# Reordering the first chunks of a state-space layer with a ternary FFN: moment rows in two groups, normalisation ahead of row evictions, transposes of chunks 2 and 3 later

## The chip, the cores and the metric

The kernel runs on the 8 cores of one Trainium2 chip. Each core takes one of the 8 batch rows (2048 tokens of 1024 channels) and all the weights; the cores exchange nothing. The time is that of the slowest core on the device, in microseconds.

## What is computed

The reference, cut to its core (biases, the layer norms' gains and the residuals are kept in the kernel too):

```
xn = layernorm(x)                                   # over 1024 channels
# branch 1: normalise once more, then a diagonal state-space scan over t
u  = layernorm(xn) * ln_gamma + ln_beta
dA = exp(-exp(log_A) * dt);  dB = B_param * dt      # [1024, 64]
h  = dA * h + dB * u[t]                             # scan over 2048 steps
y  = sum_n(C_param * h) + D_param * u[t]
y  = y @ W_out.T + b_out;    attn = xn + y
# branch 2: FFN with weights rounded to -1, 0, 1
ffn = gelu(xn @ ternary(W1).T + b1) @ ternary(W2).T + b2
out = x + attn + ffn
```

## The kernel before

The scan isn't run step by step. The state's decay is expanded around one constant in powers, so that the 64 states of a channel shrink to six "moments" (sums over the states of C times B times a power of the decay's deviation). A chunk is 128 tokens, and there are 16. For each chunk the part inside the chunk is a product with fixed triangular matrices (`PP`, made from `PF`), one for each of four powers and one for the D term: `ssm_local`, 40 matmuls. What comes from earlier chunks goes through a small running state (`S`, 21 columns per 128 channels, fed by `chunk_Q`, scaled into `Va`, transposed, evicted to `VTs`): `ssm_state`, 8 matmuls. Then `wout` multiplies with W_out. Beside this, the chunk loop transposes the normalised input into `xT` for the FFN, and ScalarE sums the absolute values of W1 for the rounding threshold. After the loop come four blocks of the first FFN product (`mm1`, L993) and of the second (`mm2`, L1012).

Each engine has an instruction list written by hand; semaphores tie them. An instruction that waits holds everything behind it on its engine. The change touches the head and the first two chunks:

- **Head, TensorE.** `moment(k)` (L926) sums the power row `wk[k]`, made by VectorE, over the states, six times, all into one PSUM region, `pQ[:, 512:1024]`. VectorE multiplies eight of the twelve sums with the gain (`mrg`, L692). `bc_pair` (L843) spreads a row of `mrg` over 128 partitions into `pY` or `pW` in turn; ScalarE evicts it as `gm[k]` (`gm_evict`, L481). The D row's `gm[4]` needs no moments and is made first. `moment_columns` (L935) turns the evicted sums (`mrow`, L553) into columns, from which VectorE makes the state's factors (L734 to L742).
- **Head, ScalarE and VectorE.** The layer norms' statistics come in pairs of chunks: `stats` and `aggregate` on VectorE, `sqrt1` on ScalarE, `finish_pair` on VectorE (L645 to L655), `sqrt2` on ScalarE, `finish_pair2` on VectorE (L660). `normalise(c)` (L499) makes `xn`, `make_u(c)` (L708 to L714) the five products with `gm`, and the scaled `cQsb` and `PP`; it releases `ssm_local(c)`. `make_V(c)` (L720 to L726) updates the state and releases `transpose_V(c)`.
- **Chunks.** In chunk c, TensorE runs `chunk_Q(c)`, `ssm_local(c)` (L884), `ssm_state(c)` (L891), `transpose_x(c+2)` (L853), `transpose_V(c+1)` (L872) and `wout(c-1)` (L908). SyncE's queue loads x (each load waits for the normalisation that frees its buffer) and W1.

## Time and profile before

| | us |
|---|---|
| median of 3 runs | 597.78 (597.02 to 626.84) |
| the profiled execution, whole | 596.93 |
| its span, slowest core (6) | 595.0 |
| spans of the 8 cores | 593.6 to 595.0 |
| TensorE busy | 576.2 (97%) |
| VectorE busy | 268.7 |
| ScalarE busy | 232.4 |

The span runs from the first to the last instruction of the slowest core; the rest of an execution's time (here 1.9 us) lies around it. A row of a timeline gives the start, the length, the engine, the line, what is written and read, how many instructions are merged in it, and in brackets the idle time ahead of it with what ended it.

### The profile page before, as it was taken

The page shows a single profiled execution, that of the slowest core. Times are in us where ns is not written, and L with a number is a line of the kernel's source. Part 1 is how long each engine was busy: PE and PEld are TensorE (multiplying, and loading weights), DVE is VectorE, ACT ScalarE, POOL GpSimd, SP SyncE. Part 2 cuts the span into 40 slices and gives each one's busy share as a digit, 9 for nine tenths or more (in the row PEclk, how much of TensorE's full clock was granted, in tenths as well). Part 3 has the DMA queues.
Part 4 walks back from the last instruction along what each step waited for, and adds up shares of the span by engine and source line. Part 5 has one row for each costly group of instructions (what it writes and reads, how often), then busy time and mean ns, then how long its engine had stood idle before and what let it go on. Part 6 is the DMA issues. An engine that isn't in the chain of part 4 may idle for free.

```text
span 595.0 us, 9011 instructions; the slowest of 8 cores (593.6 to 595.0 us)
## 1 busy us (share of the span) xinstructions
PE 576.2 (97%) x3450; PEld 294.5 (49%) x3450; DVE 268.7 (45%) x437; ACT 232.4 (39%) x301; POOL 19.2 (3%) x34
## 2 busy tenths in 40 slices
PE   5779999999999999999999999999999999999998
PEld 1467776776444444444444444444444444444445
DVE  6777888864999200000099861132222322222232
ACT  3659999996443777775334344000000000000000
POOL 6000000001000000000000000000000000000000
PEclk9779999999999999999999999999999999999999
DMA  8998989778688455660109971033333333333331
GB/s 199 198 283 284 296 258 316 265 238 286 230 324 268 145 208 213 211 213 0 66 25 307 307 213 80 3 134 114 112 129 137 116 106 107 107 106 107 106 109 69
DMA packets 21769, 104.02 MB, mean 175 GB/s; under 512 B 2998, under 2 KB 3382, under 8 KB 14816
## 3 DMA queue, kind: packets, MB, share of 16 engines
q1 hardware_dynamic: 18148, 92.10, 48.2%
q0 software_dynamic: 3280, 11.27, 6.4%
q8 instruction: 28, 0.46, 0.4%
q10 hardware_dynamic: 300, 0.09, 0.1%
q14 instruction: 13, 0.11, 0.1%
HBM read 89.04 MB, written 16.78 MB: 178 GB/s over the span
## 4 chain that ended last, share of the span: by engine, by line
PE 93%; DVE 2%; issue 2%; ACT 1%; DMA 1%; DVEq 1%; SPq 0%; ACTq 0%
PE pQ L1012 10%; PE pQ L993 9%; PE pY L1012 9%; PE pY L993 9%; PE pW L1012 9%; PE pX L993 9%; PE pW L993 9%; PE pX L1012 9%; PE pW L908 8%; PE pY L884 6%; PE pQ L926 1%; PE pY L891 1%; DMA lBC_s<-abc 1%; PE pX L853 1%; PE pQ L872 1%
## 5 line engine op out<-in xcount | busy, mean ns | idle before, releaser
L1012 PE MATMUL pQ<-w2q,h 128*128 128x512 fp8e4 (+1 forms) x288 | 59.6, 367 | 0.0
L993 PE MATMUL pQ<-xT,w1q 128*128 128x512 bf16 x256 | 57.9, 379 | 0.6 <-DVE w1q L783 0.6
L993 PE MATMUL pY<-xT,w1q 128*128 128x512 bf16 x256 | 57.9, 379 | 0.0
L993 PE MATMUL pW<-xT,w1q 128*128 128x512 bf16 x256 | 57.9, 379 | 0.0
L993 PE MATMUL pX<-xT,w1q 128*128 128x512 bf16 x256 | 57.9, 379 | 0.0
L1012 PE MATMUL pY<-w2q,h 128*128 128x512 fp8e4 x256 | 55.9, 379 | 0.0
L1012 PE MATMUL pW<-w2q,h 128*128 128x512 fp8e4 x256 | 55.9, 379 | 0.0
L908 PE MATMUL pW<-woT,yT 128*128 128x512 bf16 x240 | 54.2, 379 | 0.3 <-ACT yws L548 0.3
L1012 PE MATMUL pX<-w2q,h 128*128 128x512 fp8e4 (+1 forms) x256 | 52.5, 366 | 0.0
L708 DVE TENSOR_TENSOR u<-xn,gm 128x1024 bf16<-128x1024 bf16 x80 | 49.5, 683 | 0.2 <-ACT xn L499 0.2
L1012 PEld LDWEIGHTS pQ<-w2q,h 128*128 128x128 bf16 x288 | 28.1, 97 | 30.7
L884 PE MATMUL pY<-PP,u 128*128 128x128 bf16 x640 | 42.3, 230 | 0.0
L993 PEld LDWEIGHTS pQ<-xT,w1q 128*128 128x128 fp8e4 x256 | 25.0, 98 | 31.0 <-issue 1.1
L1012 PEld LDWEIGHTS pY<-w2q,h 128*128 128x128 bf16 x256 | 25.1, 98 | 30.2
L1012 PEld LDWEIGHTS pW<-w2q,h 128*128 128x128 bf16 x256 | 25.1, 98 | 30.2
L993 PEld LDWEIGHTS pX<-xT,w1q 128*128 128x128 fp8e4 x256 | 25.1, 98 | 30.2
L993 PEld LDWEIGHTS pY<-xT,w1q 128*128 128x128 fp8e4 x256 | 25.0, 98 | 30.2
L993 PEld LDWEIGHTS pW<-xT,w1q 128*128 128x128 fp8e4 x256 | 25.0, 98 | 30.2
L884 PEld LDWEIGHTS pY<-PP,u 128*128 128x128 bf16 x640 | 39.8, 104 | 0.3
L1012 PEld LDWEIGHTS pX<-w2q,h 128*128 128x128 bf16 x256 | 25.1, 98 | 27.0
L908 PEld LDWEIGHTS pW<-woT,yT 128*128 128x128 bf16 x240 | 22.7, 98 | 25.4 <-issue 0.5
L802 DVE TENSOR_REDUCE tot<-ab 128x1 f32<-128x16 f32 x1 | 0.2, 170 | 76.5 <-ACT junk L602 76.5
(132 smaller groups left out, 587.5 us busy)
## 6 DMA issues: line engine op xcount, KB each, us to landing
kr<-w SPq DMA_DIRECT2D x20, 1024.0 KB, 5.8
p<-w SPq DMA_DIRECT2D x13, 1024.0 KB, 7.1
g<-w SPq DMA_DIRECT2D x9, 1024.0 KB, 9.5
gx<-x SPq DMA_DIRECT2D x16, 512.0 KB, 6.7
scr_yw<-yws POOLq DMA_DIRECT2D x16, 512.0 KB, 8.3
xr<-x SPq DMA_DIRECT2D x16, 512.0 KB, 5.9
yr<-scr_yw SPq DMA_DIRECT2D x16, 512.0 KB, 6.7
out<-osb SPq DMA_DIRECT2D x15, 512.0 KB, 3.1
```

The lines of the kernel that those rows point to most:

```text
L708: dv.tensor_tensor(u[c % 2][k][:, :], xn[c % 4][:, :], gm[k][:, :], ALU.mult)
L802: dv.tensor_reduce(tot[:, 1:2], ab2[:, :], AX.X, ALU.add).then_inc(s_tot2, 1)
L853: inst = te.transpose(xbank[c % 2][:, b * 128:(b + 1) * 128], xn[c % 4][:, b * 128:(b + 1) * 128], cID[:, :])
L872: inst = te.transpose(vbank[:, i * 128:(i + 1) * 128], Va[c % 2][:, i * 128:(i + 1) * 128], cID[:, :])
L884: te.matmul(pY[:, bs], u[c % 2][k][:, bs], PP[c % 2][:, k * 128:(k + 1) * 128], start=(k == 0 and b == 4 * hb), stop=False)
L891: inst = te.matmul(pY[:, b * 128:(b + 1) * 128], VTs[c % 2][:, (b // 2) * 128:(b // 2 + 1) * 128], wv[b % 2][:, c * 128:(c + 1) * 128], st ...
L908: inst = te.matmul(pO[i][:, hf * 512:(hf + 1) * 512], yT[i % 2][:, b * 128:(b + 1) * 128], woT[:, q:q + 512], start=(b == 0), stop=(b == 7))
L926: inst = te.matmul(pQ[0:NMR, 512:1024], cC[:, k * NMR:(k + 1) * NMR], wk[k][:, :], start=(k == 0), stop=(k == NKX - 1))
L993: inst = te.matmul(pA[n % 8], w1q8[:, f * 1024 + k * 128:f * 1024 + (k + 1) * 128], x3[:, k, :, :], start=(k == 0), stop=(k == 7))
L1012: inst = te.matmul(out_psum(e, n, cs), h[b][:, f * BT + tk * 128:f * BT + (tk + 1) * 128], w2q8[:, f * 1024 + cs.start:f * 1024 + cs.stop] ...
```

## The change

Seven edits, in the head and in the first two chunks:

- The six moments are summed in two groups: 0 to 3 into `pQ[:, 512:1024]` as before, 4 and 5 into `pQ[:, 0:512]`, after the first two broadcasts. Each group has its own eviction (`mrow[0]`, `mrow[1]`), and `moment_columns` adds them with two matmuls where one stood. VectorE makes powers 4 and 5 after `mrg` and the first `finish_pair`.
- The D term leads `K_ORDER`, and `make_u` makes `cQsb` and `PP` ahead of the five products.
- ScalarE takes the square roots and the normalisation of chunk 0 ahead of the second row eviction.
- `keep_clock(n)`: 52 matmuls of 128 columns in the head whose results nobody reads.
- The state's factors (`state_factors`) come after `make_u(0)`; `make_V(1)` comes ahead of the statistics of chunks 2 and 3.
- TensorE runs `ssm_local(0)` ahead of `transpose_V(0)`, `transpose_x(1)` and `chunk_Q(0)`, and `transpose_x(2)` and `transpose_x(3)` both come after `ssm_state(1)`.
- On ScalarE `yT_evict(0)`, `VT_evict(1)` and `normalise(3)` come out of the loop, and the loop's first pass is then `yT_evict(1)`, `xT_evict(2)`, `xT_evict(3)`, `sqrt1(2)`, `VT_evict(2)`.

```
-K_ORDER = [0, 1, NU] + list(range(2, NU))
+K_ORDER = [NU] + list(range(NU))
...
                 gm_evict(0)
-                ac.wait_ge(s_mrg, 1)
-                ac.activation(mrow[0:NMR, :], pQ[0:NMR, 512:1024], AF.Copy, bias=0.0,
+                sqrt1(0)
+                normalise(0)
+                sqrt2(0)
+                gm_evict(1)
+                gm_evict(2)
+                ac.activation(mrow[0][0:NMR, :], pQ[0:NMR, 512:1024], AF.Copy, bias=0.0,
                               scale=1.0).then_inc(s_mev, 1)
-                gm_evict(1)
-                sqrt1(0)
-                gm_evict(2)
-                normalise(0)
                 gm_evict(3)
+                ac.wait_ge(s_mrow, 2)
+                ac.activation(mrow[1][0:NMR, :], pQ[0:NMR, 0:512], AF.Copy, bias=0.0,
+                              scale=1.0).then_inc(s_mev, 1)
                 gm_evict(4)
-                sqrt2(0)
                 normalise(1)
                 xT_evict(0)
                 VT_evict(0)
                 xT_evict(1)
+                yT_evict(0)
+                VT_evict(1)
                 sqrt1(1)
                 normalise(2)
                 sqrt2(1)
-                for c in range(M):
+                normalise(3)
+                for c in range(1, M):
                     yT_evict(c)
+                    if c == 1:
+                        xT_evict(2)
                     if c + 2 < M:
                         xT_evict(c + 2)
+                    if c == 1:
+                        sqrt1(2)
...
                 finish_pair(0)
+                power(4)
+                dv.drain()
+                power(5)
...
                 make_u(0)
+                state_factors()
                 make_u(1)
+                make_V(1)
                 stats(2)
                 stats(3)
...
+                def keep_clock(n):
+                    for _ in range(n):
+                        te.matmul(pX[:, 512:640], cID[:, :], cID[:, :], start=True, stop=True)
+
                 te.wait_ge(d_cC, 16)
-                for k in range(NKX):
+                for k in range(NU):
                     moment(k)
                 te.wait_ge(s_exp, 2)
+                te.wait_ge(d_cid, 16)
                 te.wait_ge(d_sel, 16)
+                keep_clock(8)
                 te.wait_ge(s_mrg, 1)
                 bc_pair(pY, 0)
                 te.wait_ge(s_gm, 1)
                 bc_pair(pW, 1)
-                moment_columns()
+                for k in range(NU, NKX):
+                    moment(k)
+                keep_clock(8)
+                transpose_x(0)
+                keep_clock(8)
                 te.wait_ge(s_gm, 2)
                 bc_pair(pY, 2)
+                keep_clock(8)
                 te.wait_ge(s_gm, 3)
                 bc_pair(pW, 3)
-                te.wait_ge(d_cid, 16)
-                transpose_x(0)
-                transpose_V(0)
-                transpose_x(1)
-                chunk_Q(0)
+                keep_clock(12)
+                moment_columns()
+                keep_clock(8)
                 te.wait_ge(s_gm, NU + 1)
                 te.wait_ge(d_we, 32)
                 for c in range(M):
                     if c >= 1 and c + 1 < M:
                         chunk_Q(c)
                     ssm_local(c)
+                    if c == 0:
+                        transpose_V(0)
+                        transpose_x(1)
+                        chunk_Q(0)
                     ssm_state(c)
-                    if c + 2 < M:
+                    if c == 1:
+                        transpose_x(2)
+                    if c >= 1 and c + 2 < M:
                         transpose_x(c + 2)
                     if c + 1 < M:
                         transpose_V(c + 1)
                     if c >= 1:
                         wout(c - 1)
```

The first place is TensorE's list in the head, from the fourth moment on. In these rows `wk_`, `xn_` and `Va_` with different numbers are different buffers, `sel` is the selector of `bc_pair`, and `pX<-cIDb` alone is `keep_clock`. Before:

```order
L926 MATMUL pQ<-wk_123,cCs 12x512
L926 MATMUL pQ<-wk_124,cCs 12x512
L926 MATMUL pQ<-wk_125,cCs 12x512
L843 MATMUL pY<-mrg,sel_126 128x512 x2
L843 MATMUL pW<-mrg,sel_126 128x512 x2
L935 MATMUL pQ<-cCs,mrow 128x12 x4
L843 MATMUL pY<-mrg,sel_126 128x512 x2
L843 MATMUL pW<-mrg,sel_126 128x512 x2
L853 MATMUL pX<-cIDb,xn_81 128x128 x8
```

And now:

```order
L940 MATMUL pQ<-wk_124,cCs 12x512
L957 MATMUL pX<-cIDb 128x128 x8
L856 MATMUL pY<-mrg,sel_127 128x512 x2
L856 MATMUL pW<-mrg,sel_127 128x512 x2
L940 MATMUL pQ<-wk_125,cCs 12x512
L940 MATMUL pQ<-wk_126,cCs 12x512
L957 MATMUL pX<-cIDb 128x128 x8
L866 MATMUL pX<-cIDb,xn_81 128x128 x8
L957 MATMUL pX<-cIDb 128x128 x8
L856 MATMUL pY<-mrg,sel_127 128x512 x2
L957 MATMUL pX<-cIDb 128x128 x8
L856 MATMUL pW<-mrg,sel_127 128x512 x2
```

Two moments, one transpose group and three groups of `keep_clock` now stand between the second and the third broadcast; the moment columns have moved behind the fourth.

The second place is ScalarE's list, as the difference of the two kernels, from the second row eviction on (`gm_88` is the eviction of the first broadcast, `gm_91` of the last, `xn_81` and `xn_82` the normalised chunks 0 and 1).

```order
+L486 ACTIVATE sd<-mv,cst 128x2
+L499 ACTIVATE xn_81<-gx_101,sb,rstd 128x1024
+L492 ACTIVATE sd_151<-y_150,cst 128x2
 L481 ACTIVATE gm_88<-pY 128x1024
-L486 ACTIVATE sd<-mv,cst 128x2
 L481 ACTIVATE gm_89<-pW 128x1024
-L499 ACTIVATE xn_81<-gx_101,sb,rstd 128x1024
+L557 ACTIVATE mrowA<-pQ 12x512
 L481 ACTIVATE gm_90<-pY 128x1024
+L561 ACTIVATE mrowB<-pQ 12x512
 L481 ACTIVATE gm_91<-pW 128x1024
```

The two square roots and the normalisation stand ahead of all four broadcasts' evictions, and the evictions of the moment sums stand among the last ones.

The third place is ScalarE's list at chunk 1, from the normalisation of chunk 2 (`xn_83`) to the `VTs` of chunk 2 (`VTs_93`). Before:

```order
L499 ACTIVATE xn_83<-gx_103,sb,rstd 128x1024
L492 ACTIVATE sd_150<-y_149,cst 128x2
L541 ACTIVATE yT_85<-pY 128x1024
L509 ACTIVATE xT<-pX 128x1024
L516 ACTIVATE VTs_94<-pQ 128x512
L499 ACTIVATE xn_84<-gx_104,sb,rstd 128x1024
L486 ACTIVATE sd<-mv,cst 128x2
L541 ACTIVATE yT_86<-pY 128x1024
```

And now:

```order
L499 ACTIVATE xn_83<-gx_103,sb,rstd 128x1024
L492 ACTIVATE sd_151<-y_150,cst 128x2
L499 ACTIVATE xn_84<-gx_104,sb,rstd 128x1024
L541 ACTIVATE yT_86<-pY 128x1024
L509 ACTIVATE xT<-pX 128x1024 x2
L486 ACTIVATE sd<-mv,cst 128x2
L516 ACTIVATE VTs_93<-pQ 128x512
```

Between `xn_84` (chunk 3) and the square root of the third pair (L486) there was nothing; now three evictions of 128x1024 stand there.

## Rows read from the trace of the kernel before

**Rows 1.** The page: busy time, and clock granted over 40 slices.
```profile
PE 576.2 (97%) x3450; PEld 294.5 (49%) x3450; DVE 268.7 (45%) x437; ACT 232.4 (39%) x301; POOL 19.2 (3%) x34
...
PEclk9779999999999999999999999999999999999999
```

**Rows 2.** Timeline of TensorE (PE), core 6, 0 to 75 us.
```profile
18.32 0.59 PE L843 MATMUL pY<-mrg,sel 8*128 8x512 bf16 x2 [1.00 <-DVE mrg L692]
...
19.18 0.95 PE L935 MATMUL pQ<-cCs,mrow 12*128 12x12 f32 x8
...
27.03 4.43 PE L884 MATMUL pY<-PP,u 128*128 128x128 bf16 x40
...
35.68 1.01 PE L853 MATMUL pX<-cIDb,xn 128*128 128x128 bf16 x8 [3.78 <-ACT xn L499]
...
37.67 4.24 PE L884 MATMUL pY<-PP,u 128*128 128x128 bf16 x40
...
42.64 0.39 PE L872 MATMUL pQ<-cIDb,Va 128*128 128x128 bf16 x4
42.86 3.62 PE L908 MATMUL pW<-woT,yT 128*128 128x512 bf16 x16
...
46.52 2.39 PE L884 MATMUL pY<-PP,u 128*128 128x128 bf16 x40
```

**Rows 3.** Timeline of VectorE (DVE), core 6, 0 to 75 us.
```profile
17.50 0.68 DVE L692 TENSOR_TENSOR mrg<-pQ,gh 8x512 bf16<-8x512 f32 x1 [1.15 <-PE pQ L926]
20.31 0.17 DVE L645 RECIPROCAL rstd<-sd 128x2 f32<-128x2 f32 x1 [2.14 <-ACT sd L486]
...
21.14 0.23 DVE L734 TENSOR_TENSOR Va<-pQ,pars 128x48 bf16<-128x48 f32 x1
...
21.70 0.66 DVE L742 TENSOR_TENSOR mst<-pQ,pars 128x8 f32<-128x8 f32 x6
...
26.46 3.09 DVE L708 TENSOR_TENSOR u<-xn,gm 128x1024 bf16<-128x1024 bf16 x5
...
30.07 0.69 DVE L628 BATCH_NORM_STATS2 bns<-gx 128x6 f32<-128x512 f32 x1
...
36.70 0.69 DVE L628 BATCH_NORM_STATS2 bns<-gx 128x6 f32<-128x512 f32 x1
...
40.01 0.17 DVE L645 RECIPROCAL rstd<-sd 128x2 f32<-128x2 f32 x1 [0.49 <-ACT sd L486]
...
41.44 3.09 DVE L708 TENSOR_TENSOR u<-xn,gm 128x1024 bf16<-128x1024 bf16 x5
```

**Rows 4.** Timeline of ScalarE (ACT), core 6, 0 to 75 us.
```profile
22.26 1.00 ACT L481 ACTIVATE gm<-pY 128x1024 bf16<-128x1024 f32 x1
23.17 1.01 ACT L481 ACTIVATE gm<-pW 128x1024 bf16<-128x1024 f32 x1
...
34.19 1.24 ACT L499 ACTIVATE xn<-gx,sb,rstd 128x1024 bf16<-128x1024 f32 x1 [0.90 <-DVE y L653]
```

**Rows 5.** TensorE's weight loads (PEld) of moments 2, 3 and 4, core 6.
```profile
13.08 0.14 PEld L926 LDWEIGHTS pQ<-wk,cCs 128*12 128x12 f32 x1 [0.71 <-issue]
13.93 0.14 PEld L926 LDWEIGHTS pQ<-wk,cCs 128*12 128x12 f32 x1 [0.71 <-issue]
...
14.96 0.09 PEld L926 LDWEIGHTS pQ<-wk,cCs 128*12 128x12 f32 x1 [0.34 <-issue]
15.39 0.09 PEld L926 LDWEIGHTS pQ<-wk,cCs 128*12 128x12 f32 x1 [0.34 <-issue]
```

**Rows 6.** Stretches of core 6: busy us of each engine, PEclk, DMA share, GB/s.
```profile
34.00:35.00 1.00, 0.00 (x0) 0.00 (x0) 0.17 (x2) 0.81 (x1) 0.00 (x0) 0.87 0.81 274
...
41.00:42.00 1.00, 1.00 (x16) 1.00 (x14) 0.84 (x3) 0.00 (x0) 0.00 (x0) 0.71 1.14 279
```

**Rows 7.** TensorE's timeline on core 5, then the stretch in which its clock rose.
```profile
36.87 4.43 PE L884 MATMUL pY<-PP,u 128*128 128x128 bf16 x40
...
42.00:43.00 1.00, 1.00 (x15) 0.89 (x13) 1.00 (x2) 0.75 (x1) 0.00 (x0) 0.85 1.13 303
```

**Rows 8.** The same product, `ssm_local(1)`, in TensorE's timeline on core 0.
```profile
37.40 2.96 PE L884 MATMUL pY<-PP,u 128*128 128x128 bf16 x40
```

More of the change, by code:

```diff
@@ L181, in build_nc @@
     lG = at("lG", 512, F32, a_W2Q + 8192)
-    mrow = at("mrow", 512, F32, a_W2Q + 10240)
+    mrow = [at("mrowA", 512, F32, a_W2Q + 10240), at("mrowB", 512, F32, a_W2Q + 27648)]
     rD = at("rD", 512, BF16, a_XT + 4096)
@@ L683, in _ @@
                 stats(0)
-                dv.drain()
-                power(4)
                 stats(1)
                 dv.drain()
-                power(5)
                 aggregate(0)
@@ L699, in _, with state_factors @@
                 q3 = pQ[:, 0:8 * NR].rearrange("p (b r) -> p b r", r=NR)
+                def state_factors():
+                    mom = pQ[:, 512:512 + 8 * NKX].rearrange("p (k b) -> p k b", b=8)
+                    dv.wait_ge(s_mom, 1)
+                    dv.wait_ge(d_par, 16)
+                    dv.wait_ge(s_zero, 1)
+                    for i in range(2):
+                        dv.tensor_tensor(
+                            v3[i][:, :, NR:NR + NKX],
+                            mom.rearrange("p k b -> p b k"),
+                            bet8.unsqueeze(2).to_broadcast([128, 8, NKX]), ALU.mult)
+                        dv.tensor_tensor(v3[i][:, :, NR + NKX:NR + NKX + 1],
+                                         D8.unsqueeze(2), bet8.unsqueeze(2), ALU.mult)
+                    for k in range(NKX):
+                        r0 = k * (k + 1) // 2
+                        inst = dv.tensor_tensor(
+                            m3[:, :, r0:r0 + k + 1],
+                            mom[:, k, :].unsqueeze(2).to_broadcast([128, 8, k + 1]),
+                            gam8.unsqueeze(2).to_broadcast([128, 8, k + 1]), ALU.mult)
+                    inst.then_inc(s_vm, 1)
                 def make_u(c):
@@ L713, in make_u @@
                                      rstd2[:, c:c + 1], None, ALU.mult)
-                    dv.tensor_scalar(PP[c % 2][:, :], PF[:, :], rstd2[:, c:c + 1], None,
-                                     ALU.mult).then_inc(s_u, 1)
+                    dv.tensor_scalar(PP[c % 2][:, :], PF[:, :], rstd2[:, c:c + 1], None, ALU.mult)
+                    for k in K_ORDER:
+                        if c == 0:
+                            dv.wait_ge(s_gm, BC_ORDER.index(k) + 1)
+                        inst = dv.tensor_tensor(u[c % 2][k][:, :], xn[c % 4][:, :], gm[k][:, :],
+                                                ALU.mult)
+                    inst.then_inc(s_u, 1)
                 def make_V(c):
@@ L885, in ssm_local @@
                                           PP[c % 2][:, k * 128:(k + 1) * 128],
-                                          start=(k == 0 and b == 4 * hb), stop=False)
+                                          start=(k == K_ORDER[0] and b == 4 * hb), stop=False)
                 def ssm_state(c):
@@ L924, in moment @@
                 def moment(k):
+                    o = 512 if k < NU else 0
                     te.wait_ge(s_w, k + 1)
-                    inst = te.matmul(pQ[0:NMR, 512:1024], cC[:, k * NMR:(k + 1) * NMR],
-                                     wk[k][:, :], start=(k == 0), stop=(k == NKX - 1))
-                    if k == NKX - 1:
+                    inst = te.matmul(pQ[0:NMR, o:o + 512], cC[:, k * NMR:(k + 1) * NMR], wk[k][:, :],
+                                     start=(k in (0, NU)), stop=(k in (NU - 1, NKX - 1)))
+                    if k in (NU - 1, NKX - 1):
                         inst.then_inc(s_mrow, 1)
                 def moment_columns():
-                    te.wait_ge(s_mev, 1)
-                    mom = pQ[:, 0:8 * NKX].rearrange("p (k h j) -> p j k h", h=2, j=4)
+                    te.wait_ge(s_mev, 2)
+                    mom = pQ[:, 512:512 + 8 * NKX].rearrange("p (k h j) -> p j k h", h=2, j=4)
                     for j in range(4):
-                        inst = te.matmul(mom[:, j, :, :], mrow[0:NMR, j * 128:(j + 1) * 128],
-                                         cC[0:NMR, NKX * NMR:CW], start=True, stop=True)
+                        for i in range(2):
+                            inst = te.matmul(mom[:, j, :, :],
+                                             mrow[i][0:NMR, j * 128:(j + 1) * 128],
+                                             cC[0:NMR, NKX * NMR:CW], start=(i == 0), stop=(i == 1))
                     inst.then_inc(s_mom, 1)
+                def keep_clock(n):
+                    for _ in range(n):
+                        te.matmul(pX[:, 512:640], cID[:, :], cID[:, :], start=True, stop=True)
                 te.wait_ge(d_cC, 16)
-                for k in range(NKX):
+                for k in range(NU):
                     moment(k)
                 te.wait_ge(s_exp, 2)
+                te.wait_ge(d_cid, 16)
                 te.wait_ge(d_sel, 16)
+                keep_clock(8)
                 te.wait_ge(s_mrg, 1)
```

29 lines of the change are left out of this document (4 added, 25 removed).

## The prediction

> **What bounds the kernel now.** I read the page first. TensorE is busy for 576.2 of the 595.0 us, and its granted clock is below full only in the second and third slice of 40 [rows 1]. So from about 45 us on the end is set by TensorE's own work, which the change leaves as it is. What can move the time is the moment at which the steady chunk loop gets going. I take as the mark the start of `ssm_local(2)`: 46.52 us on core 6, the slowest [rows 2]. An edit that moves the mark moves the end by as much; one that doesn't is worth nothing, however much earlier something else happens.
>
> Next I read the timelines of the three engines on core 6 up to the mark. Backwards from it: `wout(0)` starts at 42.86, behind `transpose_V(2)` at 42.64 [rows 2]. VectorE had finished the factors for that transpose when it went on to the products of chunk 2 at 41.44 [rows 3]; TensorE was simply later, since `ssm_local(1)` took 4.24 us where the same 40 matmuls take 2.39 at the mark [rows 2]. The clock row says why: with TensorE idle for 3.78 us before 35.68 [rows 2] the granted clock went from 1.00 to 0.50 (mean 0.87 in the stretch 34 to 35) and came back only at about 41.6 (mean 0.71 in the stretch 41 to 42) [rows 6]; that is 1.2 instead of 2.4 GHz. And the idle time itself ended with the normalisation of chunk 2, at 34.19 [rows 4], which hangs on statistics that VectorE began at 30.07, after `make_u(1)` [rows 3]. So two things made the mark: VectorE's chain (make_u(1), statistics, the factors of chunk 2), good for a `transpose_V(2)` at about 41.6, and one us of half-clock work on top.
>
> A caution on the clock: the moments at the very start are recorded at 1.00, but their weight loads stand 0.85 us apart up to 13.93 and 0.43 apart from 14.96 on [rows 5]. TensorE was slow there too, and the record doesn't say so.
>
> **The change, step by step (core 6).**
>
> *Product `mrg`.* It waits for TensorE, 1.15 us at 17.50 [rows 3]. Now it needs four moments, not six. A moment is two matmuls; the load at 15.39 is the ninth of twelve [rows 5], so moment 3 ends there, and with 0.35 us for the matmul's tail and the hand-over `mrg` starts at 15.75, 1.75 earlier. `finish_pair(0)` follows directly, since its square root no longer waits for an eviction: reciprocal at 16.4 instead of 20.31 [rows 3].
>
> *ScalarE.* `finish_pair` takes 0.7 to the value that releases ScalarE (20.31 to 21.14 with its last step [rows 3]): 17.1. Then `normalise(0)` and a square root, 1.14 and 0.19 apart from their followers (the first is 1.24 long [rows 4]): 18.5. Evictions follow 0.91 apart (22.26, 23.17 [rows 4]): `gm(0)` 18.5, `gm(1)` 19.4, `mrowA` 20.3, ready for the third broadcast at 20.8.
>
> *TensorE.* Broadcasts 0 and 1 at 16.6 to 17.4 (0.43 a matmul, from two in 0.59 [rows 2]). Powers 4 and 5 are now behind `finish_pair(0)` on VectorE; at 0.75 each (0.68 and a drain, as `mrg` [rows 3]) they are there at 17.8 and 18.5. Moments 4 and 5: 17.9 to 19.65 (four at 0.43 [rows 5]). `keep_clock`, `transpose_x(0)`, `keep_clock`: 24 matmuls of 128 columns at 0.056 (2.39 us for 40 [rows 2]), to 21.0. Only then the third broadcast. ScalarE gets it at 21.7, not 20.8; then `mrowB` at 22.6, `gm(3)` from 23.1 to 24.1. Before, that last eviction ended at 24.18 [rows 4]. So the 1.75 us are gone: spent on the normalisation put ahead and on the queue of TensorE.
>
> *Moment columns.* They used to end before the third broadcast; now they wait for `mrowB` (23.2) and are 16 instructions, not 8. Eight took 0.95 [rows 2]; I take 1.95 for 16, so VectorE has them at 25.5. Bounds: 0.7 if the second matmul of a pair overlaps the first, 2.6 if the clock is down there. The state's factors cost VectorE 1.22 us (21.14 to the end of the group at 21.70 [rows 3]) which before lay in the wait for the normalisation; now they stand ahead of `make_u(1)`, from 25.5 to 26.75. With `keep_clock(8)` behind the columns, `ssm_local(0)` starts at 25.8 instead of 27.03 [rows 2]; nobody is waiting for it.
>
> *VectorE's chain.* `make_u(1)` took 3.6 us (its products from 26.46, then to the statistics at 30.07 [rows 3]): 30.35. `make_V(1)`, 0.75, now comes ahead of the statistics: they start at 31.1, 1.05 later than 30.07. `normalise(2)` goes from 34.19 [rows 4] to 35.25.
>
> *Chunk 2's factors.* ScalarE after `normalise(2)` at 35.25: 1.14 and 0.19, `normalise(3)` 1.14, then three evictions at 0.91, and only then `sqrt1(2)`, at 40.45. `finish_pair(2)` starts at 40.8, where it started at 40.01 [rows 3]; the factors are 0.8 later as well, and `transpose_V(2)` starts at 42.5, against 42.64 [rows 2]. Moved away is `make_V(1)` from the stretch before the second statistics (36.70 [rows 3]), which gains 0.7 less the 1.05: no longer what is waited for.
>
> *The clock at that point.* `ssm_local(1)` is now over by about 34.6, 5 us earlier than it was, at full clock. Behind it TensorE has two groups of eight transposes, 0.45 us each, at 36.6 and 38.0, and nothing from 38.4 to 42.5. That is 4.1 us idle, more than the 3.78 that brought the clock down before [rows 2, 6]. So `wout(0)` starts at half clock. Half clock costs half of the time spent in it. How long: on core 6 from the work before 37.67 to about 41.6, 4.3 us [rows 2, 6]; on core 5 all 40 matmuls from 36.87 took 4.43 and the clock came back at 42.3, 5.4 or more [rows 7]; on core 0 the same 40 took 2.96 [rows 8], so 1.2 us of them, 1.6 with what preceded. Cost 2.1 us, bounds 0.8 and 2.7. I take 2.1, from the core that set the end. Before, this price was paid inside `ssm_local(1)`, where 1 us of it showed; now all of it shows.
>
> The Trainium skill, "TensorE: Matmul & The Clock Gate", Part 4, says that transposes do not count as activity for the clock as matmuls do. By it the two groups at 36.6 and 38.0 would not hold the clock, and it would add 0.2 to my sum, as `transpose_V(2)` wouldn't count toward the return. No row here separates them; the sum goes without it.
>
> *Costed at nothing:* the order of the five products and `PP` ahead of them (all are needed before the one release), the three evictions moved on ScalarE beyond `sqrt1(2)`, the loads of chunks 4 and 5, which are freed up to 4 us earlier and are wanted only at 36.7. Cover: VectorE's and TensorE's later work. If these loads push back W_out, `wout(0)` has until 42.5.
>
> **Sum.** -0.15 (`transpose_V(2)`) + 2.1 (clock) = +1.95 us on the profiled execution's 596.93: 598.9. That execution lies 0.85 below the median of 597.78, so I state 599.0.
>
> **The rivals.**
>
> 1. *The clock costs little.* TensorE goes down and comes back as fast as on core 0 [rows 8], or the two transpose groups hold it up. Then -0.15 + 0 to 0.8, and up to 0.6 less if the columns take 0.7: 596.2 to 597.6, say 597.1. For it: core 0. Against it: the slowest core counts, and each core has its own luck.
> 2. *The clock falls in the head.* Between moment 3 and broadcast 0 there is about 1 us with only eight `keep_clock` matmuls in 0.45. If it falls near 17, moments 4 and 5 and the 24 matmuls cost 1.6 more, and the whole chain behind the third broadcast with them: 600.5, to 601.4 with the long clock price. It decides when the clock is at 0.50 at about 18. For it: before, it fell at about 21 after a similar mix. Against it: 52 matmuls that only keep TensorE busy.
> 3. *Faster.* The third broadcast is not held by TensorE and the columns are cheap: ScalarE takes it at 20.8, -0.9; with columns at 0.7 another -0.6. `transpose_V(2)` at 41.0, and a clock price of 0 to 0.8: 594.9 to 596.2, say 595.6. It decides where the gain on `transpose_V(2)` exceeds the clock's price. For it: the moment work is only 1.7 us. Against it: 24 matmuls stand ahead of that broadcast in TensorE's list.
>
> **How the numbers follow.** Forecast 0.52 (597.6 to 600.0), rival 1 0.22, rival 2 0.13, rival 3 0.11, anything else 0.02. The range 595.9 to 601.2 leaves out most of rival 3 and the end of rival 2. A 2% change, about what a measurement of this kernel can tell from none, is 12 us; no case comes near it. Faster 0.01, within 2% 0.97, slower 0.02.
>
> **What would show it.** `mrg` near 15.8; the third broadcast waiting behind TensorE, `gm(3)` ending near 24.1; statistics of chunk 2 at 31.1; `transpose_V(2)` waiting about 4 us for VectorE, which waits for `sqrt1(2)`; `wout(0)` over 5 us long at a clock of 0.50. I am wrong if `wout(0)` runs in 3.6 us, or if the clock falls before `ssm_local(0)`.

## The result, and the profile after

The changed kernel takes 601.09 us (median of 5 runs, 600.78 to 701.13), the kernel before 597.51 in the same session. The ratio is 1.0062, with a 95% interval of 1.0045 to 1.0079: 3.6 us slower, clear of noise and well within 2%. (In the execution of 701.13 us the cores of one die had a mean granted clock of 0.83 to 0.84; the ratios in this document leave such executions out.) The prediction said 599.0 against 597.78, about 1.2 us slower; the direction is right, the size is three times too small.

| | before | after |
|---|---|---|
| profiled execution, whole | 596.93 | 601.09 |
| span, slowest core | 595.0 (core 6) | 599.1 (core 1) |
| spans of the 8 cores | 593.6 to 595.0 | 596.6 to 599.1 |
| `ssm_local(2)` starts (the mark) | 46.52 | 50.23 |
| from the mark to the end of the span | 548.5 | 548.9 |

The mark moved by 3.71 us and the span by 4.1, so the time was lost ahead of the mark. From the page of after, whose slowest core is core 1: busy time, and the granted clock over 40 slices.

```profile
PE 579.5 (97%) x3510; PEld 296.3 (49%) x3510; DVE 268.5 (45%) x437; ACT 232.9 (39%) x302; POOL 19.0 (3%) x34
...
PEclk9888999999999999999999999999999999999999
```

The timeline of TensorE on that core answers to [rows 2] (start us, length, engine, line, operation, count, idle time and what ended it).

```profile
16.52 0.59 PE L856 MATMUL pY<-mrg,sel 8*128 8x512 bf16 x2 [0.45 <-DVE mrg L697]
...
21.06 0.60 PE L856 MATMUL pY<-mrg,sel 8*128 8x512 bf16 x2
...
23.70 0.37 PE L950 MATMUL pQ<-cCs,mrowB 12*128 12x12 f32 x2
...
25.20 0.57 PE L950 MATMUL pQ<-cCs,mrowA 12*128 12x12 f32 x2
...
26.96 4.44 PE L897 MATMUL pY<-PP,u 128*128 128x128 bf16 x40
...
31.91 0.35 PE L875 MATMUL pQ<-cQsb,xn 128*128 128x21 bf16 x8
...
39.96 0.61 PE L866 MATMUL pX<-cIDb,xn 128*128 128x128 bf16 x8 [0.71 <-ACT xn L499]
44.49 0.59 PE L885 MATMUL pQ<-cIDb,Va 128*128 128x128 bf16 x4 [3.93 <-DVE Va L755]
44.87 5.32 PE L921 MATMUL pW<-woT,yT 128*128 128x512 bf16 x16
...
50.23 2.39 PE L897 MATMUL pY<-PP,u 128*128 128x128 bf16 x40
```

VectorE on the same core, for [rows 3]:

```profile
15.70 0.68 DVE L697 TENSOR_TENSOR mrg<-pQ,gh 8x512 bf16<-8x512 f32 x1 [0.69 <-PE pQ L940]
...
26.44 0.23 DVE L715 TENSOR_TENSOR Va<-pQ,pars 128x48 bf16<-128x48 f32 x1 [1.49 <-PE pQ L950]
...
32.36 0.33 DVE L749 COPY S<-pQ 128x168 f32<-128x168 f32 x1 [1.28 <-PE pQ L875]
...
33.04 0.69 DVE L636 BATCH_NORM_STATS2 bns<-gx 128x6 f32<-128x512 f32 x1
...
42.72 0.17 DVE L653 RECIPROCAL rstd<-sd 128x2 f32<-128x2 f32 x1 [0.91 <-ACT sd L486]
```

ScalarE on the same core, for [rows 4]:

```profile
21.76 1.02 ACT L481 ACTIVATE gm<-pY 128x1024 bf16<-128x1024 f32 x1 [0.96 <-PE pY L856]
...
23.16 1.00 ACT L481 ACTIVATE gm<-pW 128x1024 bf16<-128x1024 f32 x1
...
37.15 1.24 ACT L499 ACTIVATE xn<-gx,sb,rstd 128x1024 bf16<-128x1024 f32 x1 [0.90 <-DVE y L661]
...
40.52 1.92 ACT L509 ACTIVATE xT<-pX 128x1024 bf16<-128x1024 bf16 x2
42.33 0.29 ACT L486 ACTIVATE sd<-mv,cst 128x2 f32<-128x2 f32 x1
```

And the stretches of core 1 in which the clock changed (columns as in [rows 6]; the clock is the third number from the end):

```profile
24.00:25.00 1.00, 1.00 (x9) 1.00 (x8) 0.69 (x1) 1.00 (x2) 0.00 (x0) 0.71 0.96 238
31.00:32.00 1.00, 1.00 (x21) 1.00 (x19) 0.09 (x1) 0.28 (x1) 0.00 (x0) 0.88 0.97 238
41.00:42.00 1.00, 0.00 (x0) 0.00 (x0) 0.74 (x3) 1.00 (x2) 0.00 (x0) 0.74 1.04 418
48.00:49.00 1.00, 1.00 (x6) 0.37 (x5) 0.00 (x0) 1.00 (x2) 0.00 (x0) 0.85 0.91 291
```

What the reader is to see: the clock is at half from about 24.4 to 31.2 and again from 41.5 to 48.3. The first dip begins inside the small column matmuls. They are recorded in groups of two: the group behind the one at 23.70 starts 0.22 us later, the one behind 25.20 starts 0.42 us later, so these matmuls slowed down while they ran. It takes in all of `ssm_local(0)`, 4.44 us. `chunk_Q(0)` stands behind it in the list (31.91), and VectorE waits 1.28 us for it ahead of `make_V(1)` (32.36). The second dip takes in most of `wout(0)`.

Not all cores are like this. On cores 3 and 4 the clock held through the columns and `ssm_local(0)`, and VectorE's `make_V(1)` waits for nothing. Core 3 of after, TensorE and then VectorE:

```profile
25.17 2.40 PE L897 MATMUL pY<-PP,u 128*128 128x128 bf16 x40
...
41.71 0.59 PE L885 MATMUL pQ<-cIDb,Va 128*128 128x128 bf16 x4 [3.52 <-DVE Va L755]
42.09 6.07 PE L921 MATMUL pW<-woT,yT 128*128 128x512 bf16 x16
```

```profile
29.59 0.32 DVE L749 COPY S<-pQ 128x168 f32<-128x168 f32 x1
```

Its span is 596.7, 1.7 above the slowest core of before: close to the forecast of 1.95, though its `mrg` started at 15.07, 0.6 us ahead of core 1's, so part of the closeness is luck. The slowest core sets the time, and in this execution six of eight lost the clock in the columns or just behind them (at 23.4 to 25.3 us). Over all executions but the one of 701.13 us, 14 of 32 cores have a mean clock of 0.988 or 0.989 and a span of 598.6 us on average, 17 have 0.991 and 596.6; the slowest core was each time one of the 14.

### The profile page after: what moved, and what is told of

Same layout as the page of the kernel before. It is cut to its first block, busy times and chain, and to the rows that moved or that the text cites. A ratio compares the mean times of both kernels' runs of the same rounds, so it can differ in the third digit from the quotient of the medians.

```text
span 599.1 us, 9132 instructions; the slowest of 8 cores (596.6 to 599.1 us)
## 1 busy us (share of the span) xinstructions
PE 579.5 (97%) x3510; PEld 296.3 (49%) x3510; DVE 268.5 (45%) x437; ACT 232.9 (39%) x302; POOL 19.0 (3%) x34
## 4 chain that ended last, share of the span: by engine, by line
PE 93%; issue 1%; DVE 1%; ACT 1%; DMA 1%; DVEq 1%; SPq 0%; ACTq 0%
PE pQ L1043 10%; PE pQ L1024 9%; PE pY L1024 9%; PE pW L1043 9%; PE pY L1043 9%; PE pX L1024 9%; PE pW L1024 9%; PE pX L1043 9%; PE pW L921 8%; PE pY L897 6%; PE pQ L940 1%; PE pX L866 1%; DMA lBC_s<-abc 1%; PE pY L904 1%; PE pQ L885 1%
## 5 line engine op out<-in xcount | busy, mean ns | idle before, releaser
L921 PE MATMUL pW<-woT,yT 128*128 128x512 bf16 x240 | 55.9, 387 | 0.3 <-ACT yws L548 0.3
L897 PE MATMUL pY<-PP,u 128*128 128x128 bf16 x640 | 40.3, 225 | 0.4 <-ACT yT L541 0.4
L897 PEld LDWEIGHTS pY<-PP,u 128*128 128x128 bf16 x640 | 38.0, 101 | 0.7 <-issue 0.4
L921 PEld LDWEIGHTS pW<-woT,yT 128*128 128x128 bf16 x240 | 23.1, 100 | 26.7 <-issue 2.7
(137 smaller groups left out, 596.6 us busy)
```

The source lines that it names most:

```text
L897: te.matmul(pY[:, bs], u[c % 2][k][:, bs], PP[c % 2][:, k * 128:(k + 1) * 128], start=(k == K_ORDER[0] and b == 4 * hb), stop=False)
L921: inst = te.matmul(pO[i][:, hf * 512:(hf + 1) * 512], yT[i % 2][:, b * 128:(b + 1) * 128], woT[:, q:q + 512], start=(b == 0), stop=(b == 7))
```

## The experiments

The start of `mrg` differs by some 3 us from core to core and from run to run, as two loads land sooner or later: the one that `wk[0]` waits for, and x for the statistics of chunk 1, for which VectorE waited 2.86 us on core 6 of e2, 2.26 on core 6 of e6 and not at all on core 1 of after. To compare dependences I therefore count from the start of `mrg` on the slowest core. "To V(2)" is from there to `transpose_V(2)`; "V(2) to Q(2)" from there to `chunk_Q(2)`, with `wout(0)` inside, 3.68 at full clock. The prediction's numbers were 26.75 and 5.78.

| kernel | median us | ratio to before, 95% interval | `mrg` | to V(2) | V(2) to Q(2) |
|---|---|---|---|---|---|
| before, core 6 | 597.51 | | 17.50 | 25.14 | 3.68 |
| after, core 1 | 601.09 | 1.0062 (1.0045 to 1.0079) | 15.70 | 28.79 | 5.54 |
| after, core 3 (not the slowest) | | | 15.07 | 26.64 | 6.29 |
| e1_no_keep | 601.73 | 1.0067 (1.0054 to 1.0080) | 15.89 | 29.03 | 5.75 |
| e2_hold_stall | 599.84 | 1.0045 (1.0030 to 1.0060) | 17.71 | 30.14 | 3.68 |
| e3_keep_in_columns | 601.16 | 1.0061 (1.0049 to 1.0073) | 16.43 | 27.91 | 6.16 |
| e4_q_first | 600.78 | 1.0057 (1.0045 to 1.0069) | 16.40 | 27.28 | 6.62 |
| e11_clock_held | 599.52 | 1.0024 (1.0015 to 1.0033) | 16.63 | 27.92 | 3.73 |
| e6_chunks_only | 599.48 | 1.0041 (1.0028 to 1.0053) | 19.64 | 25.24 | 6.07 |
| e7_head_only, core 1 | 598.26 | 1.0012 (0.9999 to 1.0025) | 16.71 | 27.33 | 3.68 |
| e5_v2_first | 598.91 | 1.0025 (1.0015 to 1.0036) | 14.76 | 24.71 | 3.68 |
| e8_chunks_v2_first | 597.36 | 1.0000 (0.9991 to 1.0010) | 17.25 | 20.70 | 3.67 |
| e10_wout1_first | 597.85 | 0.9996 (0.9986 to 1.0005) | 17.84 | 20.69 | 3.67 |
| e9_early_stats | 597.58 | 0.9994 (0.9982 to 1.0005) | 18.22 | 23.75 | 5.11 |
| e12_early_stats_v2 | 596.86 | 0.9984 (0.9975 to 0.9994) | 17.87 | 20.61 | 3.68 |

Each ratio is to runs of before on the same chip in the same session; those medians lie between 597.41 and 597.87. A profile is one execution, and in e2 and e6 it caught one some 2 us above its median, with a late `mrg`.

### The matmuls that only keep TensorE busy

```diff
                 def keep_clock(n):
-                    for _ in range(n):
+                    for _ in range(0):
```

> The changed kernel with its 52 keep_clock matmuls left out; nothing else changes, and the output doesn't depend on them. Theory A (they cost nothing and hold the clock through the head): without them the granted clock falls around 18 to 21 us on most cores, moments 4 and 5 or the broadcasts behind them run at half clock, and with ssm_local(0) and chunk_Q(0) at half clock too the time is as after or up to 1.5 us above, 601 to 602.5. Theory B (they stand in TensorE's list ahead of the third broadcast and the fall at 24 comes anyway): gm(2) is evicted 0.9 us earlier and the moment columns are ready about 0.8 us earlier; the time is 0.5 to 1 us below after, 600.0 to 600.5. The third row eviction's wait for TensorE (0.96 us on core 1) should be gone in both.

Measured 601.73, no different from after within the intervals. Both mechanisms are there, on different cores. Core 6, the slowest, and then core 7 in TensorE's timeline:

```profile
18.00 3.15 PE L940 MATMUL pQ<-wk,cCs 128*12 128x512 f32 x4 [0.27 <-DVE wk L672]
```

```profile
17.13 1.88 PE L940 MATMUL pQ<-wk,cCs 128*12 128x512 f32 x4 [0.26 <-DVE wk L672]
...
23.95 3.71 PE L897 MATMUL pY<-PP,u 128*128 128x128 bf16 x40
```

On cores 2, 3 and 6 the clock fell at 17.2 to 18.5 us, on core 6 the two moments took 3.15 instead of 1.88, and their spans are 598.6 to 599.9. On the other five it held until 21 to 24, and without the extra matmuls these are early: core 7 has `transpose_V(2)` 25.9 us after `mrg` and a span of 594.8. So `keep_clock` takes away the worst case at 17 in after (not always, as e2 shows below) and costs the good cores 1 us or more: the cores with a mean clock of 0.991 have spans of 594.9 on average here and 596.6 in after. The slowest core decides, and for it one is worth the other.

### Holding the clock in the stall

```diff
+                    if c == 1:
+                        for _ in range(60):
+                            te.matmul(pW[:, 0:128], cID[:, :], cID[:, :], start=True, stop=True)
                     if c + 1 < M:
                         transpose_V(c + 1)
```

> The changed kernel with 60 more matmuls of 128 columns, whose results nobody reads, in the wait ahead of transpose_V(2). Theory (half clock after the stall costs 1.7 us): wout(0) takes 3.6 us instead of 5.3 on the cores that had lost their clock at 41, and the time falls by 1.5 to 1.8 us to about 599.4. Rival (the clock price is paid somewhere else or the later loop absorbs it): wout(0) shortens and the time stays within 0.5 us of 601.1. On cores whose clock is lost before the 60 matmuls start, they last 6.4 us and delay transpose_V(2) by up to 2 us, so those come nearer to the slow ones.

Measured 599.84: 1.0045 instead of 1.0062, about 1 us less, though the two intervals overlap. TensorE on core 6:

```profile
43.46 4.56 PE L1000 MATMUL pW<-cIDb 128*128 128x128 bf16 x60
47.85 0.39 PE L885 MATMUL pQ<-cIDb,Va 128*128 128x128 bf16 x4
48.08 3.62 PE L921 MATMUL pW<-woT,yT 128*128 128x512 bf16 x16
```

`wout(0)` is at full clock on all eight cores, 3.4 to 3.6 us. The gain is smaller than 1.9, since the clock had gone on all eight cores by the time the 60 matmuls began (it fell at 37 to 42 us). They then last 4.3 to 5.1 us, where they take 3.51 at full clock in e11 below, and hold up the transpose themselves. The theory holds in its mechanism; of the forecast gain of 1.5 to 1.8 about 1.0 came.

The profile shows one thing more. The head of e2 is that of after, with all its `keep_clock` matmuls, and still the clock fell at 18.3 to 19.2 us on cores 0, 3 and 6, where TensorE had waited 2.2 to 2.7 us for a `mrg` that came late (0.45 us on core 1 of after). Core 6:

```profile
18.53 1.00 PE L856 MATMUL pY<-mrg,sel 8*128 8x512 bf16 x2 [2.18 <-DVE mrg L697]
...
20.32 3.59 PE L940 MATMUL pQ<-wk,cCs 128*12 128x512 f32 x4
```

Moments 4 and 5 take 3.59 us there instead of 1.88, and that core is the slowest of an execution of 602.29 us.

### Holding the clock in the columns

```diff
                         for i in range(2):
                             inst = te.matmul(mom[:, j, :, :],
...
+                        if j < 3:
+                            keep_clock(4)
                     inst.then_inc(s_mom, 1)
```

> The changed kernel with 12 more keep_clock matmuls, four behind each of the first three pairs of moment columns. Theory (the stretch of small column matmuls lets the clock fall at 24.4 us on six cores, and ssm_local(0), with chunk_Q(0) behind it, then runs at half clock on the path): the clock stays at 1.00 through ssm_local(0), which takes 2.4 us instead of 4.4, chunk_Q(0) is done by 30, make_V(1) no longer waits, the statistics of chunk 2 start at 31.5 to 32 instead of 33.04, and the time falls by 1.0 to 1.5 us to about 599.8. Rival (the fall comes from somewhere else): ssm_local(0) stays at 4.4 us and the time rises by 0.5 us.

In this profile the mechanism is confirmed on all eight cores: `ssm_local(0)` takes 2.40 everywhere. The time is not: 601.16, as after. TensorE on core 5:

```profile
27.80 2.40 PE L897 MATMUL pY<-PP,u 128*128 128x128 bf16 x40
...
39.81 1.01 PE L866 MATMUL pX<-cIDb,xn 128*128 128x128 bf16 x8 [0.71 <-ACT xn L499]
44.34 0.58 PE L885 MATMUL pQ<-cIDb,Va 128*128 128x128 bf16 x4 [3.52 <-DVE Va L755]
44.72 5.94 PE L921 MATMUL pW<-woT,yT 128*128 128x512 bf16 x16
```

`transpose_V(2)` comes 0.9 us sooner after `mrg`, but the clock now falls at 37 to 39 us on most cores, ahead of `transpose_x(3)` (1.01 instead of 0.61), and returns only at 46.5 to 49.4. `wout(0)` takes 5.5 to 5.95 instead of 5.32 (core 1 of after). The gain of the first dip is given back in the second. That is the pattern of core 3 of after too. Cause and effect are shown for the first dip; that the second grows because the first is gone is what both cases show, and why it does so isn't settled here.

### The order of chunk 0 on TensorE

```diff
-                    ssm_local(c)
                     if c == 0:
                         transpose_V(0)
                         transpose_x(1)
                         chunk_Q(0)
+                    ssm_local(c)
```

> The changed kernel with TensorE's old order in chunk 0: transpose_V(0), transpose_x(1) and chunk_Q(0) ahead of ssm_local(0). Theory (with a half clock, chunk_Q(0) behind the 40 matmuls of ssm_local(0) makes VectorE wait 1.28 us ahead of make_V(1)): this wait is gone, the statistics of chunk 2 start at 31.8 instead of 33.04, transpose_V(2) at 43.2 instead of 44.5, and the time falls by 1.2 us to 599.9, with the clock as low as before. Rival (the order doesn't matter, since ssm_local(0) is then late itself): ssm_state(0) and chunk 1 follow later and the time is unchanged within 0.4 us.

Measured 600.78. VectorE and then TensorE on core 1:

```profile
31.09 0.32 DVE L749 COPY S<-pQ 128x168 f32<-128x168 f32 x1
```

```profile
43.68 0.59 PE L885 MATMUL pQ<-cIDb,Va 128*128 128x128 bf16 x4 [3.92 <-DVE Va L755]
44.06 6.40 PE L921 MATMUL pW<-woT,yT 128*128 128x512 bf16 x16
```

The wait of 1.28 us ahead of `make_V(1)` is gone, and `transpose_V(2)` is 27.28 us after `mrg` instead of 28.79. So `chunk_Q(0)` behind `ssm_local(0)` was on the path, worth 1.5 with the columns. But `wout(0)` takes 6.40 instead of 5.32 and takes 1.1 of it back. Of the 1.2 forecast, 0.3 arrived, which the intervals don't tell from nothing.

### The clock held everywhere

Beside the columns, 32, 10 and 60 matmuls ahead of `transpose_x(2)`, `transpose_x(3)` and `transpose_V(2)`:

```diff
                     if c == 1:
+                        hold_clock(32)
                         transpose_x(2)
+                        hold_clock(10)
                     if c >= 1 and c + 2 < M:
                         transpose_x(c + 2)
+                    if c == 1:
+                        hold_clock(60)
```

> The changed kernel with its clock held through all its waits: 12 more keep_clock matmuls in the moment columns, and 32, 10 and 60 of the same kind ahead of transpose_x(2), transpose_x(3) and transpose_V(2). Theory (the dependences alone put ssm_local(2) within 1 us of before; everything beyond is clock, and it comes back in another place when it is held in one): the clock stays at 1.00 from 16 us on, wout(0) takes 3.6 us, ssm_local(2) stands 31.5 us behind mrg instead of 34.5, and the time falls by 2.5 to 3 us to 598 to 598.6. Rival (the dependences cost the time and the clock only fills it): less than 1 us falls off, 600 or more.

Measured 599.52, ratio 1.0024. TensorE on core 1:

```profile
44.55 0.38 PE L885 MATMUL pQ<-cIDb,Va 128*128 128x128 bf16 x4 [0.57 <-DVE Va L755]
44.83 3.61 PE L921 MATMUL pW<-woT,yT 128*128 128x512 bf16 x16
```

Five of eight cores never left 1.00 after 20 us, three dipped once near 26.5, although the same 12 matmuls stand in their columns as in e3; over the nine executions that its ratio uses, 22 of 72 cores have a mean clock of 0.997, as those three have. So the 12 matmuls make the first dip rarer, they don't exclude it. The ratios 1.0062 and 1.0024 differ by 2.3 us, with intervals that don't overlap: that part of the loss is clock. Of the 1.4 us that are left the 12 matmuls weigh about 1.3 themselves: "to V(2)" is 27.92 here and 26.64 on core 3 of after, where the clock held without them. By this estimate next to nothing is left for the dependences, as the prediction had it (-0.15). The forecast of 598 to 598.6 was 1 us too low, since it gave the 12 matmuls no price.

### The two halves apart

Before's head with the new order from `yT_evict(0)` on (e6), and the new head with before's chunks (e7). The edits are those of the change, taken alone, but for one: `ssm_local(0)` ahead of `chunk_Q(0)` is in neither half. Of the first, on TensorE:

```diff
-                    if c + 2 < M:
+                    if c == 1:
+                        transpose_x(2)
+                    if c >= 1 and c + 2 < M:
                         transpose_x(c + 2)
```

> The kernel before with only the change's order in the chunks: transposes of chunks 2 and 3 behind ssm_state(1), make_V(1) ahead of the statistics of chunks 2 and 3, ScalarE's order from yT_evict(0) on; its head is that of before. Theory (the chunk part alone makes the 4 us wait and the loss of the clock behind it, and the head adds the later factors and chunk_Q(0) behind ssm_local(0)): transpose_V(2) at 42.2 with 4 us of wait ahead of it, wout(0) over 5 us long, ssm_local(2) at 48 instead of 46.5, time 598.5 to 599.5. Rival (the head alone is to blame): time within 0.5 us of before, 597.4.

> The changed kernel with the chunk order of before (chunk_Q(0) ahead of ssm_local(0), transpose_x(2) behind ssm_state(0), make_V(1) behind the statistics, ScalarE's loop as before); the head is the changed one. Theory (the head makes the state's factors 1 us late on VectorE, and nothing else): statistics of chunk 2 at 30.9 instead of 30.07, normalisation of chunk 2 at 35.0, ssm_local(2) at 47.3 to 48, time 598.2 to 599.2. Rival (the head gains 1 us, as mrg comes 1.75 us earlier): time 596.5.

e6 took 599.48 and e7 598.26, each in its forecast. The chunks alone cost 0.41% (2.4 us), the head alone 0.12% (0.7 us, its interval touches none). Together they would be 3.2 us; the whole change costs 3.7, and the 0.5 between them are within the intervals and would also have to hold the edit that neither has. The stall of 3.8 us ahead of `transpose_V(2)` and the long `wout(0)` (4.6 to 6.2 us) are there with the chunks alone and absent with the head alone. The head alone has `transpose_V(2)` 2.2 us later after `mrg` than before, for a `mrg` that comes 1.75 sooner: 0.4 us, which the interval allows.

### What the stall hangs on

VectorE had to pass the statistics of chunks 4 and 5 and a square root queued behind three evictions before it came to `make_V(2)`. Turned round, on the changed kernel (e5) and on the kernel with the new chunk order alone (e8):

```diff
                 finish_pair2(1)
+                make_V(2)
+                make_u(2)
                 for c in range(M):
...
-                    if c == 1:
-                        sqrt1(2)
                     if c + 1 < M:
                         VT_evict(c + 1)
+                    if c == 1:
+                        yW_evict(0)
+                        sqrt1(2)
```

> The changed kernel with make_V(2) and make_u(2) ahead of the statistics of chunks 4 and 5 on VectorE, and on ScalarE sqrt1(2) behind VT_evict(2) and yW_evict(0). Theory (the 4 us of TensorE's wait ahead of transpose_V(2) come from VectorE's order: the state update of chunk 2 is queued behind statistics and a square root that it doesn't need, and this wait is also what costs the clock): transpose_V(2) starts at 40.5 instead of 44.5 on a core like the slow one of after, ssm_local(2) at 44.5 to 46 instead of 50.2, and the time is 596.0 to 597.5, at or a little below the kernel before. Rival (the wait moves on: normalise(4) and transpose_x(4) come later, since the statistics are): TensorE waits 3 us or more at transpose_x(4), and the time stays within 1.5 us of 601.1.

> The previous two ideas together: the head of before, the change's chunk order, and make_V(2) and make_u(2) ahead of the statistics of chunks 4 and 5. Theory (VectorE's order sets transpose_V(2), and with the state update first the transposes behind ssm_state(1) are worth their gain): the state update of chunk 2 done at 37.5, transpose_V(2) at 38.5, ssm_local(2) at 42.5 to 44 instead of 46.5, and if the later loop keeps it the time is 593.5 to 595.5, below both kernels. Rival (transpose_x(4) waits for the later statistics and gives it back): ssm_local(2) is early but the time is within 1 us of before.

e5 took 598.91, above its forecast of 596.0 to 597.5, e8 597.36, above 593.5 to 595.5. TensorE in e5, core 3, and in e8, core 6:

```profile
39.47 0.39 PE L889 MATMUL pQ<-cIDb,Va 128*128 128x128 bf16 x4
39.70 3.62 PE L925 MATMUL pW<-woT,yT 128*128 128x512 bf16 x16
...
43.35 2.39 PE L901 MATMUL pY<-PP,u 128*128 128x128 bf16 x40
```

```profile
41.83 2.39 PE L895 MATMUL pY<-PP,u 128*128 128x128 bf16 x40
...
46.45 0.61 PE L864 MATMUL pX<-cIDb,xn 128*128 128x128 bf16 x8 [1.78 <-ACT xn L499]
47.87 0.38 PE L883 MATMUL pQ<-cIDb,Va 128*128 128x128 bf16 x4 [0.81 <-DVE Va L734]
48.34 5.06 PE L919 MATMUL pW<-woT,yT 128*128 128x512 bf16 x15
```

The stall is gone in both, as forecast: the mark is at 43.35, 3.2 us ahead of before, and at 41.83, 4.7 ahead. In e5 `ssm_local(3)` then follows after 10.1 us (at 53.49) where before takes 7.0, behind waits of 1.88 us for the normalisation of chunk 4 and 0.81 for VectorE, and `ssm_local(4)` after 8.7 instead of 7.4: the wait moved on, in part as its rival said. In e8 nearly all of it is returned within one chunk: 1.78 us of wait for the normalisation of chunk 4, whose statistics now come later, 0.81 for VectorE, and a `wout(1)` that is mostly at half clock (5.06). `ssm_local(3)` starts at 53.44 there. That the rival took effect in this way also limits what the mark tells: it stands for the end only while VectorE keeps up behind it.

Putting `wout(1)` ahead of that wait (`if c == 2: wout(1)` ahead of `transpose_x(4)`) left the time where it was, 597.85. On core 6 `ssm_local(3)` does start earlier, at 52.39, but behind a wait of 2.69 us for VectorE's `PP`, and it takes 4.02 us at a fallen clock: VectorE is the bound of these chunks, as the rival said.

> The kernel of e8_chunks_v2_first with wout(1) ahead of transpose_x(4) and transpose_V(3) on TensorE. Theory (the gain at ssm_local(2) was lost in the wait for normalise(4) at transpose_x(4) and the clock behind it): no wait at transpose_x(4), ssm_local(3) at 51.5 instead of 53.4, bound by VectorE's make_u(3), and the time is 595 to 596. Rival (VectorE is the bound of these chunks, whatever TensorE's order): ssm_local(3) and the time stay within 0.5 us of e8, 597.4.

### A version that is faster

Two more on the kernel before. In e9 the statistics of chunks 2 and 3 come directly behind `mrg` instead of behind `make_u(1)`, into a wait of 2.14 us [rows 3], and ScalarE's `sqrt1(1)` comes ahead of `normalise(1)`:

```diff
                                  ALU.mult).then_inc(s_mrg, 1)
+                stats(2)
+                stats(3)
+                dv.drain()
+                aggregate(1)
                 finish_pair(0)
...
                 make_u(0)
+                finish_pair(1)
                 make_u(1)
```

> The kernel before with the statistics of chunks 2 and 3 on VectorE directly behind mrg, where it waited 2.14 us for a square root, finish_pair(1) ahead of make_u(1), and the pair's square root on ScalarE ahead of normalise(1). Theory (what holds TensorE for 3.8 us before chunk 1 is the normalisation of chunk 2, which hangs on these statistics, and the clock falls in that wait): the wait ahead of transpose_x(2) is gone, ssm_local(1) starts at 33 instead of 37.7, at full clock, ssm_local(2) at 41 instead of 46.5, and the time is 591.5 to 593.5. Rival (the loads of W1 or VectorE's work then set the pace of the loop): ssm_local(2) is early and the chunks after it are longer than 7.2 us; time 595 to 597.

TensorE's wait ahead of `transpose_x(2)` is gone, but then VectorE stands twice for x (2.77 us in all), as it now asks for chunks 4 and 5 sooner than they are loaded (core 6):

```profile
34.68 0.69 DVE L628 BATCH_NORM_STATS2 bns<-gx 128x6 f32<-128x512 f32 x1 [0.67 <-DMA gx<-x]
...
38.07 0.69 DVE L628 BATCH_NORM_STATS2 bns<-gx 128x6 f32<-128x512 f32 x1 [2.10 <-DMA gx<-x]
```

The time is 597.58, no different from before and 4 us above the forecast of 591.5 to 593.5. The stall only moved: `transpose_V(2)` waits 3.95 us for VectorE on this core, `wout(0)` takes 4.90, and the mark is at 47.28. With `make_V(2)` and `make_u(2)` ahead of those statistics, as in e5:

> The kernel of e9_early_stats with make_V(2) and make_u(2) ahead of the statistics of chunks 4 and 5 on VectorE, and on ScalarE yW_evict(0) and sqrt1(2) behind VT_evict(2). In e9 transpose_V(2) waited 4 us for VectorE, which stood 2.8 us for the loads of chunks 4 and 5. Theory (this is the only wait left ahead of the loop): transpose_V(2) at 38 instead of 42, wout(0) at full clock, ssm_local(2) at 42 instead of 46.5, transpose_x(4) without a wait over 1 us, and the time is 592.5 to 594.5, below both kernels. Rival (the loads of x set the pace, as they come later than their statistics are wanted): the wait moves to normalise(4) and transpose_x(4), ssm_local(3) is not earlier than 52, and the time stays above 595.5.

```profile
38.48 0.39 PE L878 MATMUL pQ<-cIDb,Va 128*128 128x128 bf16 x4
...
42.36 2.39 PE L890 MATMUL pY<-PP,u 128*128 128x128 bf16 x40
...
46.08 0.61 PE L859 MATMUL pX<-cIDb,xn 128*128 128x128 bf16 x8 [0.88 <-ACT xn L499]
47.50 0.38 PE L878 MATMUL pQ<-cIDb,Va 128*128 128x128 bf16 x4 [0.81 <-DVE Va L733]
```

This is core 4, the slowest. The time is 596.86, ratio 0.9984 with 0.9975 to 0.9994: 1.0 us faster than before and 4.7 (0.78%) faster than the changed kernel by the two ratios. It lies above the forecast of 592.5 to 594.5. The mark is 4.2 us earlier than in before, but from there to the end of the span it takes 551.9 us instead of 548.5, so 3.4 of the 4.2 are returned. Nearly all of that is gone by `ssm_local(4)` (59.80; before 60.95): TensorE waits 0.88 us for the normalisation of chunk 4, which hangs on VectorE's later statistics, and 0.81 and 1.18 us for VectorE's factors of chunks 3 and 4.

## Why the prediction was right or wrong

**Right: the head up to the last eviction.** `mrg` at 15.70 (forecast 15.75), third broadcast at 21.06 (21.0), `gm(2)` at 21.76 after 0.96 us of wait for TensorE (21.7), the last eviction from 23.16 (23.1). The 1.75 us won at `mrg` are gone by there, as said. Two slips had no effect: the load at 15.39 is the tenth that is recorded (the ninth product starts then), and between the second and the third broadcast stand two groups of `keep_clock`, not three; the prediction counted these 24 matmuls rightly.

**Wrong: the step "Moment columns", with the clock in the columns and in `ssm_local(0)`.** The step took 1.95 us for the columns at full clock; it named 2.6 as the bound at half clock, and the factors came at 26.44, 0.94 later than the 25.5 forecast. Counted from `mrg`, 0.78 of that is the difference to core 3, where the clock held. Worse was "`ssm_local(0)` starts at 25.8; nobody is waiting for it". The order in the list says otherwise: `chunk_Q(0)` is behind it and `make_V(1)` waits for `chunk_Q(0)`. At full clock (2.4 us) that wait is nothing, as on core 3, where `chunk_Q(0)` is done at 28.4 and `make_V(1)` starts at 29.59; at 4.44 it is 1.28 us. The cover was named nowhere, nor what it costs when it is gone. The prediction's own sign of failure, a clock that falls ahead of `ssm_local(0)`, came true (24.4 against 26.96). e4 removed this wait. Together the two, less 0.3 for factors that took 0.96 instead of 1.25, make the statistics 1.94 late (33.04 against 31.1) and `transpose_V(2)` 1.99 (44.49 against 42.5). Where the clock held, on core 3, `transpose_V(2)` came 26.64 us after `mrg`, against the forecast's 26.75: the dependences were right, the clock was not.

**Right: the stall and its price.** 3.93 us of wait against 4.1, set by `sqrt1(2)` behind three evictions (42.33), and from `transpose_V(2)` to `chunk_Q(2)` 5.54 us, so a price of 1.86 where 2.1 was taken (bounds 0.8 and 2.7). e2 and e11 confirm it, e5 and e8 that it hangs on VectorE's and ScalarE's order. The text had `ssm_local(1)` "over by about 34.6, 5 us earlier than it was"; before it ended at 41.9, so that would be 7.3, and what was measured is 36.7. The wait was set by the other end and didn't change by it.

**The sum.** Forecast +1.95 at the mark, measured +3.71: +1.99 for the later `transpose_V(2)`, -0.24 for the clock price. Another 0.4 came behind the mark, which is within what cores differ by there (548.3 to 549.0 us from the mark to the end in before, 548.3 to 549.1 in after). The last step of the sum failed on its own: +1.95 on an execution of 596.93 gives 598.9, but that execution lies 0.85 below the median, and on the median of 597.78 the same sum gives 599.7. With 599.0 only 1.2 of its own 1.95 us were forecast. Rival 2, the clock falling in the head (0.13), named the mechanism and the time, 600.5 to 601.4, but the wrong place: in after it fell at 23 to 25 and not at 17. The fall in its place is real too: on three cores of e1, without `keep_clock`, and on three cores of e2, with it. Its upper end of 601.4 is 0.3 more than its own terms give (598.9 + 1.6 + 0.6), and the lower end of rival 3, 594.9, is 0.4 below its terms. Its chance was too low, since the slowest of eight cores needs only one to be unlucky, which the text used against rival 1 and not for rival 2. Rival 3, and rival 1 on the slowest core, didn't occur.

The range to 601.2 holds 601.09 by 0.1 us. That is partly luck: the upper end came from rival 2, with a fall of the clock in another place.

## What to carry to other kernels

Where a stretch of TensorE can run at either clock, cost all that stands behind it in the list at both, and take for the slowest of eight cores the unlucky case. Filling one wait to hold the clock pays only if the next wait is filled or gone too: e3 and e4 gave back in `wout(0)` most of what they won, while the held clock in all waits (e11) brought 2.3 us. An operation moved ahead to keep one engine supplied delays what it was moved past: ask in the timeline of that engine who wants the delayed one, and when.
